# Three interleaved chains on one core: new orders without a common boundary, and products into an unused bank while PE waits

## The chip, the core and the metric

The kernel runs on one core of a Trainium2 chip. The metric is the device time of one execution in microseconds (us). Five engines run side by side, each in its own program order: PE (TensorE; its matmuls, and its weight loads, PEld, which overlap them), DVE (VectorE), ACT (ScalarE), POOL (GpSimd) and SP, which issues the DMAs. They meet only at semaphores. PE's clock is granted at one of two levels, 1.2 and 2.4 GHz; the profile gives the granted share (1.0 is 2.4 GHz, 0.5 is 1.2 GHz).

## The reference, cut to what matters

Two decoder layers of three sublayers each, on x of 128 sequences x 64 positions x 128 channels. Every sublayer adds to x what it makes of the normalised x.

```python
x = x + mamba_block(layernorm(x))            # in-projection, causal conv, selective scan, gated norm, MLP
x = x + advisor_xattn(layernorm(x), ctx)     # three gathered context rows a position, two softmaxes of 3
x = x + bitnet_ffn(layernorm(x))             # 8-bit activations, ternary weights, gelu, 128 -> 512 -> 128
x = x + conv_attn(layernorm(x))              # 16-head causal attention, conv over its output, attention again
x = x + xattn(layernorm(x), ctx, mask)       # 16-head attention over ctx
x = x + moe(layernorm(x))                    # 8 experts of 128 -> 256 -> 128, weighted by the top 2 gates
```

## The kernel before, in words

The 128 sequences are cut into 16 groups of 8 (`GROUPS`, `NB`); a group is four tiles of 128 rows (`T`, two sequences each). The work on one group is three chains, one after the other: chain A is the whole first layer (mamba block, advisor attention, FFN), chain B is the causal self-attention of the second layer (two passes of four tiles), chain C the output projection of B, the cross-attention and the eight experts. Each chain has PSUM banks of its own: `PA` (three banks), `PB` (two) and `PC` (three), so a chain can't start on the next group before it is through with the last one, and A(i), B(i-1) and C(i-2) run at the same time.

Each engine has its own generator for each chain (`chain_a`, `chain_b`, `chain_c`), which stops at a `yield` between pieces of work. The order in which an engine takes the pieces is written out in the table `ORDER`, one string of the letters A, B, C for each engine; PE's has 124 letters, of DVE's 106 letters 41 are A, 26 B and 39 C. `interleave` makes three new generators for each step i and takes a piece of the chain that the next letter names. So the program has these stages:

- head: chain A of group 0 alone, with the preparation of the weights in between (`setup`)
- fill: A(1) with B(0), by the strings `fill_...`
- fourteen periods: A(i), B(i-1), C(i-2) for i = 2 to 15, each time by the same string; a period ends when all three chains have ended
- drain: B(15) with C(14), by `drain_...`
- tail: C(15) alone

Names used below: `xB` is what A hands to B (it is A's last piece, made from the products L1669 of the FFN in `PA`), `h` and `fh` are the normalised inputs of A and B, L1514 and L1678 turn them on PE. L1908 is an expert's second product (`PC`), L1225 on DVE adds it to the output tile `acc` (`acc` has one such step for each expert), L1212 makes the hidden half of an expert on DVE. L1488 and L1787 are the first two steps of C on PE: they turn `cx`, the result of B, and project it. L1775 weighs the values with the probabilities (in B with `PB`, in C with `PC`), L1837 makes C's scores, L1848 turns C's probabilities. L1581 and L1585 are the gate norm and the output projection of the mamba block.

```python
            for i in range(2, groups):
                interleave(ORDER["tensor"], {"A": chain_a(i), "B": chain_b(i - 1), "C": chain_c(i - 2)})
```

Of the kernel before, what the change touches and what calls it, by code (L numbers as in the profile page):

```python
# [10 lines left out]
ALU = mybir.AluOpType  # L11
# [3 lines left out]
P = 128  # L15
# [5 lines left out]
N = T * P  # L21
GROUPS = BATCH // NB
H = 16
HD = D // H
# [20 lines left out]
    "pool": "ABCAAAAAABBCCAAA",  # L45
    "vector": ("ABABACACBCBBAAABACBAACABAABCACCACBABACCCBBCCCABAACBBBCABCCCBCCABCCCBACCACBACBCAACCBACCBCAA"
               "AACAACAACAAABACA"),
    "scalar": ("CABAABAAABCBBAACABBACCBCBAACCBBACCCBABCCAABAABCCBCBABBBCABBACBACBAACCCBABCCACBBCACAACBAABA"
               "AAAA"),
    "tensor": ("CCABABBABACBACBBCBCAABBACBABCABCBCBABCCBCABABCBCCABABABCBACCBCBBCACABBBCCBCBAACBCCBCCBBCBC"  # L50
               "BCABCABCBCCBACAACAABCBCCBACAAAAAAA"),
    "fill_pool": "ABABAAABAAAAA",
    "fill_vector": "ABBABBBAABAABAABAAABAABAABAABBAABABABBBBAAABABAAABBAAAAAAAAAABAABAB",
    "fill_scalar": "BABBBBAABBAAAABAAABABABABBAAABAABBBAABBBABBAAABBAABBABAAAABAAAAABB",
    "fill_tensor": ("BABBBBAABBABABBABABABABABBABBBABABAABABABBABBABBBAABBBBAABBBABAAABABBAAAABAAAABBB"),
    "drain_pool": "CBBCBC",
    "drain_vector": "BCCCBCBBBCBBCCCCBBCCCBBCCBCBCCCBCBCBBBCCCBCCBCBCCCBCCCBCBCCBCCCBC",
    "drain_scalar": "CCCCBCCBBBBCCBBBCBCCBBCCBBCCCBCBBBBBBCBBCCCBCBCBBCCBCBCBBC",
    "drain_tensor": ("CCCCBCCBBBBCBCBBCBBCBCBCCBBCBBCCBBBCBCCBCBCCBBBBBCCBBBCCCBCBCBCBCBCBCBCCBCBCBCBBCBCBCBCC"),
# [36 lines left out]
def program(nc, a, out, groups=GROUPS):  # L96
    ctx = ExitStack()
    with ctx:
# [258 lines left out]
        def interleave(order, chains):  # L357


            for chain in chains.values():  # L360
                next(chain)
            for which in order:
                if which in chains:
                    next(chains[which], None)

        def alone(chain):

            for _ in chain:
                pass

        def until(chain, label):

            for at in chain:
                if at == label:
                    break
# [135 lines left out]
        def _(pool):  # L511
# [117 lines left out]
            interleave(ORDER["fill_pool"], {"A": chain_a(1), "B": chain_b(0)})  # L629
            for i in range(2, groups):  # L630
                interleave(ORDER["pool"], {"A": chain_a(i), "B": chain_b(i - 1), "C": chain_c(i - 2)})
# [1319 lines left out]
```

## Time and profile before

| | |
|---|---|
| time, median of 3 runs | 2515.18 us (2514.28 to 2519.87) |
| the profiled execution: its time / the span in its trace | 2514.34 / 2512.5 us |
| busy, PE / DVE / ACT / POOL | 2141.3 / 1885.7 / 1150.1 / 459.8 us |
| granted PE clock, mean over the span | 0.909 |
| head and fill / fourteen periods / drain and tail | 275.7 / 2007.1 / 229.7 us |

A time is that of a whole execution; the span runs from the first to the last instruction of the program, so 1.8 us lie outside it. Busy times of engines overlap. The five stages are read off the trace where their first and last instructions stand.

### The profile page before, as it was taken

The numbers are of one execution on the slowest core, as the hardware profiler recorded it, in microseconds if no ns is written. First come the engines' busy times: TensorE is split into PE (matmuls) and PEld (weight loads), VectorE is DVE, ScalarE is ACT, GpSimd is POOL, SyncE is SP. The second block draws the span as 40 slices with busy tenths as digits, with TensorE's granted clock in tenths as the row PEclk, the third lists the DMA queues.
The fourth block names the chain that finished last, engine by engine and source line by source line (L and its number), as shares of the span: only waits on it lengthen the run. The fifth ranks groups of instructions, "written<-read, shape, count | busy, mean of one in ns | idle before, by whom it ended". The sixth has DMA issues, their size and how long they took to land.

```text
span 2512.5 us, 71183 instructions
## 1 busy us (share of the span) xinstructions
PE 2141.3 (85%) x30394; PEld 1599.2 (64%) x30410; DVE 1885.7 (75%) x6077; ACT 1150.1 (46%) x2019; POOL 459.8 (18%) x948
## 2 busy tenths in 40 slices
PE   3467898989989898998989898998989899897867
PEld 2344676766667676766767676666767676675655
DVE  5455778787887888788787878788788878876444
ACT  2143545546454544545354554645454454544321
POOL 3121112111221212212211211122121211220000
PEclk7677799999999999999999999999999999998877
DMA  4000000000000000000000000000000000000000
GB/s 112 7 5 8 2 15 6 15 6 8 8 6 15 6 15 6 15 6 2 15 6 15 6 15 6 8 9 6 15 6 15 6 15 6 2 4 6 4 6 5
DMA packets 64045, 27.35 MB, mean 11 GB/s; under 512 B 32601, under 2 KB 62625, under 8 KB 63729
## 3 DMA queue, kind: packets, MB, share of 16 engines
q1 hardware_dynamic: 61568, 22.35, 3.5%
q8 instruction: 239, 3.92, 0.6%
q10 hardware_dynamic: 2160, 0.45, 0.1%
q14 instruction: 78, 0.63, 0.1%
HBM read 18.60 MB, written 4.19 MB: 9 GB/s over the span
## 4 chain that ended last, share of the span: by engine, by line
PE 57%; DVE 24%; ACT 10%; issue 6%; POOL 2%; SPq 1%; DMA 0%; another core or an unknown queue 0%; DVEq 0%; POOLq 0%
PE PC L1908 7%; PE PB L1775 4%; PE PA L1595 3%; DVE acc L1225 2%; PE PA L1581 2%; PE PA L1600 2%; DVE nmx L1051 2%; PE PB L1720 2%; PE PB L1742 2%; PE PC L1775 2%; PE PC L1848 2%; PE PB L1761 2%; PE PB L1711 2%; PE PC L1880 2%; PE PB L1732 2%
## 5 line engine op out<-in xcount | busy, mean ns | idle before, releaser
L1908 PE MATMUL PC<-mw,room_hidden 128*128 128x128 f32 x2048 | 259.4, 280 | 2.1 <-DVE acc L1225 2.0
L1908 PEld LDWEIGHTS PC<-mw,room_hidden 128*128 128x128 f32 x2048 | 241.5, 192 | 13.1 <-issue 5.0
L537 POOL TENSOR_TENSOR rs<-var,mhalf 128x8 f32<-128x8 f32 (+1 forms) x64 | 75.6, 1181 | 879.4 <-DVE var L775 366.6
L1051 DVE TENSOR_REDUCE nmx<-PB 128x16 f32<-128x1024 f32 x128 | 156.0, 1219 | 60.7 <-PE PB L1720 60.6
L1378 ACT ACTIVATE room_turn<-PB 128x512 f32<-128x512 f32 x256 | 138.9, 595 | 106.8 <-PE PB L1742 106.2
L1775 PE MATMUL PB<-Vx,room_turn 128*64 128x54 f32 x4096 | 162.2, 238 | 25.2 <-ACT room_turn L1378 25.2
L1225 DVE SCALAR_TENSOR_TENSOR acc<-PC,cwt,acc 128x128 f32<-128x128 f32 x512 | 143.8, 343 | 52.9 <-PE PC L1908 52.5
L1775 PEld LDWEIGHTS PB<-Vx,room_turn 128*64 128x64 f32 x4096 | 144.8, 151 | 52.9 <-ACT room_turn L1378 41.6
L1435 ACT ACTIVATE room_hidden<-PC,mb 128x512 f32<-128x512 f32 x128 | 87.6, 685 | 134.9 <-PE PC L1882 134.8
L1374 ACT ACTIVATE shift<-PB 16x256 bf16<-16x256 bf16 x128 | 47.9, 374 | 198.3 <-PE PB L1726 197.6
L1416 ACT ACTIVATE room_prob<-room_prob 128x512 f32<-128x512 f32 x128 | 77.7, 631 | 85.0 <-DVE room_prob L1133 85.0
L1720 PEld LDWEIGHTS PB<-room_keys 32*64 32x64 f16 x4096 | 67.2, 107 | 76.2 <-issue 57.1
L584 POOL TENSOR_TENSOR prod<-O,sc 128x192 f32<-128x192 f32 x128 | 60.8, 511 | 289.3 <-DVE sc L955 289.3
L1256 ACT ACTIVATE room_cturn<-PC 128x512 f32<-128x512 f32 x128 | 69.6, 594 | 89.7 <-PE PC L1848 87.8
L1212 DVE TENSOR_SCALAR room_hidden<-PC,mb 128x512 f32<-128x512 f32 x128 | 95.3, 744 | 9.5 <-PE PC L1882 9.2
L1880 PE MATMUL PC<-bhh,mw1h 128*128 128x512 f16 x256 | 102.2, 399 | 0.1
L1732 PE MATMUL PB<-shift,pick 80*128 80x256 bf16 x512 | 81.1, 283 | 24.7 <-ACT shift L1374 24.7
L1881 PE MATMUL PC<-bhl,mw1h 128*128 128x512 f16 x256 | 101.1, 395 | 0.0
L1882 PE MATMUL PC<-bhh,mw1l 128*128 128x512 f16 x256 | 100.8, 394 | 0.0
L1124 DVE TENSOR_TENSOR room_prob<-PC,maskE 128x512 f32<-128x512 f32 x128 | 87.4, 683 | 17.5 <-PE PC L1837 17.5
L1742 PE MATMUL PB<-room_keys 32*64 32x64 f16 x4096 | 96.6, 199 | 4.7
L1720 PE MATMUL PB<-room_keys 32*64 32x64 f16 x4096 | 96.0, 198 | 4.7
(365 smaller groups left out, 5289.6 us busy)
## 6 DMA issues: line engine op xcount, KB each, us to landing
xin<-in_x_dram SPq DMA_DIRECT2D x16, 256.0 KB, 3.0
ctxn<-in_ctx_dram SPq DMA_DIRECT2D x16, 256.0 KB, 3.1
out_dram<-acc SPq DMA_DIRECT2D x16, 256.0 KB, 2.3
idsb<-in_itok_BxS_dram SPq DMA_DIRECT2D x32, 64.0 KB, 2.6
maskE<-in_mask_Bx1xSxS_ff_dram SPq DMA_DIRECT2D x16, 128.0 KB, 2.3
room_cturn<-in_L_ffn_W_dram SPq DMA_DIRECT2D x1, 1024.0 KB
room_hidden<-in_L_ffn_W_dram SPq DMA_DIRECT2D x2, 256.0 KB
w_in<-in_L_attn_W_in_dram ACTq DMA_DIRECT2D x1, 274.0 KB, 3.3
```

The source lines that it names most:

```text
L1051: v.tensor_reduce(nmx[:, t % 2, :], PB[:, :, :].rearrange("p k (a s) -> p (k a) s", s=S), AX.X, ALU.max, negate=True).then_inc(sig("shift_ ...
L1212: v.tensor_scalar(hid[:, e % 2, 1, :], PC[:, 1, :], mb1[:, 2 * e + 1:2 * e + 2], 0.0, ALU.add, ALU.max).then_inc(sig("hid_dve"), 1)
L1225: ins = v.scalar_tensor_tensor(acc[:, t, :], PC[:, 2, t * P:t * P + P], cwt[:, t, e - 1:e], acc[:, t, :], ALU.mult, ALU.add)
L1378: act.activation(PT[:, t % 2, q, :, :].rearrange("p a s -> p (a s)"), PB[:, q, :], ACT.Exp).then_inc(sig("PT_ready"), 1)
L1720: ins = mm(PB[S * b:S * b + S, j % 2, at:at + S], augT[rows_, t, 0, c_, S * b:S * b + S], augT[rows_, t, 1, c_, S * b:S * b + S], start=Fa ...
L1732: mm(PB[:, j % 2, at:at + 256], pick[:, j, :], shift[:, t % 2, :], start=(j < 2), stop=False, skip_group_check=True)
L1742: ins = mm(PB[S * h2:S * h2 + S, j % 2, at:at + S], augT[rows_, t, 1, 2 * cc + h2, S * b:S * b + S], augT[rows_, t, 0, 2 * cc + h2, S * b: ...
L1775: ins = mm(dst[S * b:S * b + S, VW * a_:VW * a_ + 3 * VW], src[:, t % 2, j % 2, 2 * (j // 2) + cc, S * b:S * b + S], vals[:, at:at + 3 * V ...
L1880: mm(PC[:, c_, :], hi, bhh[:, :], start=True, stop=False)
L1881: mm(PC[:, c_, :], hi, bhl[:, :], start=False, stop=False)
L1882: mm(PC[:, c_, :], lo, bhh[:, :], start=False, stop=True).then_inc(sig("w1_ps"), 1)
L1908: ins = mm(PC[:, 2, tile(t)], hid[:, e % 2, c_, tile(t)], mw2[:, 2 * e + c_, :], start=(c_ == 0), stop=(c_ == 1))
```

## The change

`interleave` goes, and with it the common boundary: `flow` makes one endless generator for each chain (`stream`: chain A of groups 1 to 15, B of groups 0 to 15, C of groups 0 to 14), and `follow` takes a piece of the stream that the next letter names. The strings of `ORDER` are all new. They have the same number of letters a period, but the letters are shifted against the pieces: the fill has one more piece of A on PE, ACT and POOL and two on DVE, two more of B on DVE, two of C on PE and one on DVE and ACT; the drain has as many fewer. So the first pieces of the next A, B and C stand at the end of a period.

On PE, `follow`, `until` and `alone` call `rest` between pieces in the head, fill, drain and tail. `rest` issues as many products as the next digit of `WARM` says, each of a 128x128 identity with itself repeated over 512 columns, bf16, written into a bank that no chain uses at that time and that nobody reads: 56 in the head, 71 in the fill, 43 in the drain, 72 in the tail, 242 in all. None stands in the fourteen periods. To free a bank for it in the head, three turned weights (`cvT`) move to other banks, and DVE copies them out with two instructions in place of one.

```diff
 ORDER = {
-    "pool": "ABCAAAAAABBCCAAA",
+    "pool": "BCAAABAABACCAAAA",
...
+WARM = {
+    "head": "910006000870000130000240020000390100000",
+    "fill": "000024100002003800000011002003000000002000000000000003080125062000108010000000311000",
+    "drain": "00000404200010002250000022000002001000000081000020000000000000000000000000220000100000",
+    "tail": "009400401937025036040160611000000000000000",
 }
...
-        def interleave(order, chains):
...
-            for chain in chains.values():
+        def stream(chain, first_, last):
...
+            for i in range(first_, last):
+                yield from chain(i)
...
+        def follow(order, streams, rest=lambda: None):
...
+            for which in order:
+                rest()
+                next(streams[which], None)
...
+        def flow(chain_a, chain_b, chain_c):
...
+            streams = {"A": stream(chain_a, 1, groups), "B": stream(chain_b, 0, groups), "C": stream(chain_c, 0, groups - 1)}
...
-                v.tensor_scalar(cvT[:, :, :], PC[:, 2, 0:384].rearrange("p (a b) -> p a b", a=3), HD ** -0.5, None, ALU.mult)
+                v.tensor_scalar(cvT[:, 0:2, :], PB[:, 0, 256:512].rearrange("p (a b) -> p a b", a=2), HD ** -0.5, None, ALU.mult)
+                v.tensor_scalar(cvT[:, 2, :], PC[:, 0, 384:512], HD ** -0.5, None, ALU.mult)
...
+            def resting(stage, dst, columns):
...
+                counts = iter(WARM[stage])
...
+                def rest():
+                    for _ in range(int(next(counts, "0")) * N // columns):
+                        mm(dst, identb[:, :], identb[:, :].unsqueeze(1).broadcast_to([P, columns // P, P]), start=True, stop=True)
...
-            interleave(ORDER["fill_tensor"], {"A": chain_a(1), "B": chain_b(0)})
-            for i in range(2, groups):
-                interleave(ORDER["tensor"], {"A": chain_a(i), "B": chain_b(i - 1), "C": chain_c(i - 2)})
-            interleave(ORDER["drain_tensor"], {"B": chain_b(groups - 1), "C": chain_c(groups - 2)})
-            alone(chain_c(groups - 1))
+            alone(head, rest)
+            streams = flow(chain_a, chain_b, chain_c)
+            follow(ORDER["fill_tensor"], streams, resting("fill", PC[:, 0, :], N))
+            for _ in range(2, groups):
+                follow(ORDER["tensor"], streams)
+            follow(ORDER["drain_tensor"], streams, resting("drain", PA[:, 2, :], N))
+            alone(chain_c(groups - 1), resting("tail", PA[:, 2, :], N))
```

Three places of the orders follow. Lines of the changed kernel are numbered otherwise: L1940 there is L1908 here, L1520 is L1488, L1546 is L1514, L1819 is L1787, L1710 is L1678, L1807 is L1775, L1613 and L1617 are L1581 and L1585, L1244 is L1225, L1231 is L1212, L1039 is L1020, L1030 is L1011.

**The boundary on DVE**, from the last pieces of A's FFN to the start of the next period: `room_chan` is the 8-bit hidden tile of the FFN, `rc` and `cx` the last normalisation of B. First before, then the changed kernel.

```order
L1225 SCALAR_TENSOR_TENSOR acc<-PC,cwt,acc 128x128 x4
L1011 TENSOR_SCALAR room_chan<-room_seg 128x512 x3
L1071 RECIPROCAL rc<-PB 128x16
L1073 TENSOR_TENSOR cx<-PB,rc 128x128
L1011 TENSOR_SCALAR room_chan<-room_seg 128x512
L1225 SCALAR_TENSOR_TENSOR acc<-PC,cwt,acc 128x128 x4
L1020 SCALAR_TENSOR_TENSOR xB<-PA,asc,xb 128x128 x4
```

```order
L1030 TENSOR_SCALAR room_chan<-room_seg 128x512 x4
L1231 TENSOR_SCALAR room_hidden<-PC,mb 128x512
L1244 SCALAR_TENSOR_TENSOR acc<-PC,cwt,acc 128x128 x4
L1090 RECIPROCAL rc<-PB 128x16
L1092 TENSOR_TENSOR cx<-PB,rc 128x128
L1039 SCALAR_TENSOR_TENSOR xB<-PA,asc,xb 128x128 x4
...
L1050 TENSOR_SCALAR fh<-xB,fmv,frs 128x128 x4
L1244 SCALAR_TENSOR_TENSOR acc<-PC,cwt,acc 128x128 x4
```

The four pieces of the FFN now stand together; behind them come the hidden half of the last expert, the sum of the last but one and `cx`, and then `xB`. The sum of the last expert is gone from this place: it stands behind the next `h` and `fh`.

**The boundary on PE**, from the last product of B (L1775) to the start of the next A and B. First before, then the changed kernel.

```order
L1775 MATMUL PB<-Vx,room_turn 64x54 x16
L1663 MATMUL PA<-identb,room_chan 128x128 x4
L1908 MATMUL PC<-mw,room_hidden 128x128 x8
L1663 MATMUL PA<-identb,room_chan 128x128 x4
...
L1669 MATMUL PA<-f2T,room_chan 128x128 x8
L1488 MATMUL PC<-ident,cx 128x128 x4
L1787 MATMUL PC<-owT,bhT 128x128 x4
L1514 MATMUL PA<-ident,h 128x128 x4
L1678 MATMUL PB<-ident,fh 128x128 x4
L1522 MATMUL PA<-w_in,hT 128x128 x4
```

```order
L1807 MATMUL PB<-Vx,room_turn 64x54 x16
L1695 MATMUL PA<-identb,room_chan 128x128 x8
...
L1701 MATMUL PA<-f2T,room_chan 128x128 x8
L1940 MATMUL PC<-mw,room_hidden 128x128 x8
L1520 MATMUL PC<-ident,cx 128x128 x4
L1546 MATMUL PA<-ident,h 128x128 x4
L1819 MATMUL PC<-owT,bhT 128x128 x4
L1710 MATMUL PB<-ident,fh 128x128 x4
L1554 MATMUL PA<-w_in,hT 128x128 x4
```

In both, rows that only alternate L1663 with L1669 (L1695 with L1701) are left out. The last product of the experts moves from between the FFN's steps to behind them, and C's projection from ahead of the turning of `h` to behind it.

**The gate norm on PE**, in the middle of the mamba block. First before, then the changed kernel.

```order
L1567 MATMUL PA<-identb 128x1
L1573 MATMUL PA<-room_mix 64x64 x32
L1726 MATMUL PB<-identb,shs 128x128 x2
L1837 MATMUL PC<-room_hidden 64x64 x32
L1732 MATMUL PB<-shift,pick 128x256 x4
L1742 MATMUL PB<-room_keys 64x64 x32
L1837 MATMUL PC<-room_hidden 64x64 x32
L1775 MATMUL PB<-Vx,room_turn 64x54 x16
L1581 MATMUL PA<-ones,room_gate 128x128 x8
L1585 MATMUL PA<-w_out,room_chan 128x128 x8
L1711 MATMUL PB<-causalb,identb 128x512 x2
```

```order
L1869 MATMUL PC<-room_hidden 64x64 x32
L1599 MATMUL PA<-identb 128x1
L1605 MATMUL PA<-room_mix 64x64 x32
L1758 MATMUL PB<-identb,shs 128x128 x2
L1869 MATMUL PC<-room_hidden 64x64 x32
L1764 MATMUL PB<-shift,pick 128x256 x4
L1774 MATMUL PB<-room_keys 64x64 x32
L1613 MATMUL PA<-ones,room_gate 128x128 x8
L1617 MATMUL PA<-w_out,room_chan 128x128 x8
L1807 MATMUL PB<-Vx,room_turn 64x54 x16
L1743 MATMUL PB<-causalb,identb 128x512 x2
```

C's first scores (L1837, now L1869) move up ahead of the scan's products, and B's weighing of the values (L1775, now L1807) moves from ahead of the gate norm to behind the output projection.

## Rows read from the trace of the kernel before

**Rows 1.** The page: PE's busy time, and its granted clock in 40 slices.

```profile
PE 2141.3 (85%) x30394; PEld 1599.2 (64%) x30410; DVE 1885.7 (75%) x6077; ACT 1150.1 (46%) x2019; POOL 459.8 (18%) x948
...
PEclk7677799999999999999999999999999999998877
```

**Rows 2.** Busy times by stage: stretch, length, engines' busy us, then granted clock.

```profile
38.30:143.40 105.10, 44.92 (x306) 29.85 (x307) 61.83 (x241) 20.99 (x34) 17.56 (x24) 0.61 0.04 9
143.40:275.70 132.30, 99.27 (x1320) 67.79 (x1321) 75.02 (x239) 52.38 (x90) 23.30 (x51) 0.73 0.03 6
275.70:2282.80 2007.10, 1812.63 (x26568) 1363.77 (x26581) 1622.73 (x5231) 1002.39 (x1764) 392.84 (x812) 0.95 0.04 9
2282.80:2412.50 129.70, 105.46 (x1572) 80.25 (x1572) 69.71 (x198) 41.68 (x79) 7.83 (x15) 0.83 0.02 5
2412.50:2512.50 100.00, 66.61 (x584) 50.42 (x584) 44.55 (x131) 21.85 (x38) 2.97 (x6) 0.69 0.01 3
```

**Rows 3.** Timeline of DVE (start us, us): one instruction of A, twelve periods apart.

```profile
416.14 0.16 DVE L775 TENSOR_SCALAR var<-mv 128x4 f32<-128x4 f32 x1
...
2135.75 0.16 DVE L775 TENSOR_SCALAR var<-mv 128x4 f32<-128x4 f32 x1
```

**Rows 4.** Timeline of PE at one boundary; in brackets idle time before and its releaser.

```profile
1410.17 1.14 PE L1775 MATMUL PB<-Vx,room_turn 128*64 128x54 f32 x32 [0.27 <-ACT room_turn L1378]
...
1411.99 2.00 PE L1908 MATMUL PC<-mw,room_hidden 128*128 128x128 f32 x16
...
1417.32 1.16 PE L1787 MATMUL PC<-owT,bhT 128*128 128x128 f32 x8 [0.69 <-ACT bhT L1256]
1421.08 1.10 PE L1514 MATMUL PA<-ident,h 128*128 128x128 f32 x4 [2.60 <-DVE h L779]
1422.11 1.24 PE L1678 MATMUL PB<-ident,fh 128*128 128x128 f32 x4
```

**Rows 5.** Timeline of DVE at the same boundary.

```profile
1407.67 0.74 DVE L1212 TENSOR_SCALAR room_hidden<-PC,mb 128x512 f32<-128x512 f32 x1
...
1413.18 0.42 DVE L1011 TENSOR_SCALAR room_chan<-room_seg 128x512 bf16<-128x512 f32 x1
1414.03 1.13 DVE L1225 SCALAR_TENSOR_TENSOR acc<-PC,cwt,acc 128x128 f32<-128x128 f32 x4 [0.43 <-PE PC L1908]
1416.33 1.13 DVE L1020 SCALAR_TENSOR_TENSOR xB<-PA,asc,xb 128x128 f32<-128x128 f32 x4 [1.17 <-PE PA L1669]
```

**Rows 6.** Busy times by stretch, as in group 2: behind that boundary.

```profile
1421.00:1431.00 10.00, 9.92 (x62) 6.68 (x62) 7.90 (x32) 5.11 (x8) 3.28 (x6) 0.83 0.00 0
```

**Rows 7.** Timelines of DVE (one row) and PE around the gate norm.

```profile
1453.81 0.69 DVE L1124 TENSOR_TENSOR room_prob<-PC,maskE 128x512 f32<-128x512 f32 x1 [1.00 <-PE PC L1837]
...
1456.58 1.87 PE L1775 MATMUL PB<-Vx,room_turn 128*64 128x54 f32 x32
1459.42 3.96 PE L1581 MATMUL PA<-ones,room_gate 128*128 128x128 f32 x16 [0.97 <-ACT room_gate L1310]
```

**Rows 8.** Timeline of PE in the tail: products of 512 columns, 16 bit, at either clock.

```profile
2481.27 0.63 PE L1880 MATMUL PC<-bhh,mw1h 128*128 128x512 f16 x1
2481.70 0.63 PE L1881 MATMUL PC<-bhl,mw1h 128*128 128x512 f16 x1
...
2485.10 0.38 PE L1880 MATMUL PC<-bhh,mw1h 128*128 128x512 f16 x1
2485.31 0.38 PE L1881 MATMUL PC<-bhl,mw1h 128*128 128x512 f16 x1
```

**Rows 9.** Timeline of PE in the tail: steps of the cross-attention and the projection behind it.

```profile
2436.99 1.96 PE L1775 MATMUL PC<-cVx,room_cturn 128*64 128x54 f32 x32 [2.38 <-ACT room_cturn L1256]
...
2445.46 1.96 PE L1775 MATMUL PC<-cVx,room_cturn 128*64 128x54 f32 x32 [2.38 <-ACT room_cturn L1256]
...
2462.92 2.07 PE L1787 MATMUL PC<-ewo,bhT 128*128 128x128 f32 x8 [0.69 <-ACT bhT L1256]
```

**Rows 10.** Timeline of DVE in the head: the wait for the weights.

```profile
38.28 0.69 DVE L671 TENSOR_REDUCE fabs<-room_hidden 128x1 f32<-128x512 f32 x1 [2.62 <-DMA mb<-in_L_ffn_b_dram]
```

More of the change, by code:

```diff
@@ L44 @@
 ORDER = {
-    "pool": "ABCAAAAAABBCCAAA",
[L46 to L59, printed above, removed]
+    "pool": "BCAAABAABACCAAAA",
@@ L355, in first, with alone, until @@
             return isinstance(i, int) and i == 0
-        def interleave(order, chains):
-            for chain in chains.values():
+        def stream(chain, first_, last):
[7 more added lines that the diff above has]
+            streams = {"A": stream(chain_a, 1, groups), "B": stream(chain_b, 0, groups), "C": stream(chain_c, 0, groups - 1)}
+            for chain in streams.values():
                 next(chain)
[L362 to L366, printed above, removed]
+            return streams
+        def alone(chain, rest=lambda: None):
             for _ in chain:
-                pass
-        def until(chain, label):
+                rest()
+        def until(chain, label, rest=lambda: None):
             for at in chain:
+                rest()
                 if at == label:
@@ L1236, in _ @@
             alone(head)
-            interleave(ORDER["fill_vector"], {"A": chain_a(1), "B": chain_b(0)})
-            for i in range(2, groups):
-                interleave(ORDER["vector"], {"A": chain_a(i), "B": chain_b(i - 1), "C": chain_c(i - 2)})
-            interleave(ORDER["drain_vector"], {"B": chain_b(groups - 1), "C": chain_c(groups - 2)})
+            streams = flow(chain_a, chain_b, chain_c)
+            follow(ORDER["fill_vector"], streams)
+            for _ in range(2, groups):
+                follow(ORDER["vector"], streams)
+            follow(ORDER["drain_vector"], streams)
             alone(chain_c(groups - 1))
@@ L1443, in _ @@
             alone(head)
[L1444 to L1447 removed]
+            streams = flow(chain_a, chain_b, chain_c)
+            follow(ORDER["fill_scalar"], streams)
+            for _ in range(2, groups):
+                follow(ORDER["scalar"], streams)
+            follow(ORDER["drain_scalar"], streams)
             alone(chain_c(groups - 1))
@@ L1909, in chain_c @@
                     ins.then_inc(sig("w2_ps"), 1)
-            head, rest = chain_a(0), setup()
+            head, weights = chain_a(0), setup()
+            rest = resting("head", PC[:, 2, :], N)
             for label in ("A08", "A14", "A18"):
-                until(head, label)
-                next(rest, None)
-            alone(head)
-            interleave(ORDER["fill_tensor"], {"A": chain_a(1), "B": chain_b(0)})
-            for i in range(2, groups):
-                interleave(ORDER["tensor"], {"A": chain_a(i), "B": chain_b(i - 1), "C": chain_c(i - 2)})
-            interleave(ORDER["drain_tensor"], {"B": chain_b(groups - 1), "C": chain_c(groups - 2)})
-            alone(chain_c(groups - 1))
+                until(head, label, rest)
+                next(weights, None)
+            alone(head, rest)
+            streams = flow(chain_a, chain_b, chain_c)
+            follow(ORDER["fill_tensor"], streams, resting("fill", PC[:, 0, :], N))
+            for _ in range(2, groups):
+                follow(ORDER["tensor"], streams)
+            follow(ORDER["drain_tensor"], streams, resting("drain", PA[:, 2, :], N))
+            alone(chain_c(groups - 1), resting("tail", PA[:, 2, :], N))
 _INS = ['x', 'ctx_1024', 'itok_BxS_0_7', 'itok_BxS_0_4092', 'mask_Bx1xSxS2_ff0', 'L0_attn_norm1_w', 'L0_attn_W_in',
```

32 lines of the change are left out of this document (23 added, 9 removed).

## Prediction, made before the changed kernel ran

> **What bounds the kernel now.** I read the page first. PE is busy for 85% of the span, more than any other engine, and its granted clock is lower at both ends of the run than in the middle [rows 1]. The reader is to see two different kernels in these rows: a middle that runs at nearly full clock, and ends that don't.
>
> The busy times by stage put numbers on that [rows 2]. The fourteen periods take 2007.10 us, 143.4 us each, with PE busy 1812.63 us (129.5 us a period) at a clock of 0.95. Twelve periods lie between the two rows of DVE, (2135.75 - 416.14) / 12 = 143.3 us, so every period is alike [rows 3]. The ends are the rest: head from 38.3 us on, fill, drain and tail have clocks of 0.61, 0.73, 0.83 and 0.69, and PE is idle for 60, 33, 24 and 33 us in them.
>
> So two things can shorten the run: a shorter period, which counts fourteen times, and a faster clock or fewer waits at the ends, which count once. A period holds 143.4 - 129.5 = 13.9 us in which PE does nothing; no order can take more than that and what the clock costs.
>
> Inside a period I looked for the waits of PE. The longest is at the boundary: PE has done C's projection, L1787, and then waits 2.60 us for A's `h` [rows 4]. The chain behind it is on DVE: the last piece of the FFN ends at 1413.60, then comes the sum of the last expert, then 1.17 us of waiting for PE's FFN products, then `xB` at 1416.33 [rows 5]. PE's products were late because L1908, 2.00 us of work, stood between them [rows 4].
>
> **The change, part by part.** All terms are against the profiled execution's own time, 2514.34 us (span 2512.5 and 1.8 outside it); it lies 0.8 us under the median of the runs shown, which is no difference.
>
> *The boundary, fourteen times.* DVE now does four FFN pieces in a row, then a hidden half (0.74), a sum (1.13) and `cx` (two small instructions; I put them at 0.5, under half of the sum's 1.13), then `xB`. The hidden half no longer stands ahead of the FFN's maxima, which gives 0.74 us, and with L1908 behind the FFN PE's products no longer hold `xB`. From 1413.60 - 0.74 = 1412.86 the three end at about 1415.2: `xB` starts 1.1 us sooner [rows 5]. But PE's new order gives most of that back. L1787 stood in the wait for `h`, where it was free; now it stands between `h` and `fh` and costs its 1.16 us there [rows 4]. B's turned input comes at 1422.11 - 1.1 + 1.16, no sooner than now. What is left is DVE's: the sum of the last expert, 1.13 us, goes from ahead of `xB` into gaps behind `fh`, and I count 0.3 us for it.
>
> The wait for `h` itself gets L1908's 2.00 us to fill it, so PE stands still for less time in one piece. Behind the boundary the clock is 0.83 over 10 us in which PE is busy for 9.92 us [rows 6]; at full clock the same work would take 9.92 x 0.17 = 1.7 us less. I take a third of it, 0.5 us: `h` comes only 1.1 us sooner and L1787 no longer stands ahead of it, so a wait of about two us stays.
>
> *The gate norm, fourteen times.* C's scores come sooner, so DVE's wait of 1.00 us for them goes, and what L1581 waits for follows on DVE and comes up to 1 us sooner. Against it, L1775 (1.87 us here) leaves its place, where it covered most of the time before L1581, and goes behind L1585 [rows 7]. B's next tile then waits for it. Lower bound: 1.0 us gained. Upper bound: nothing comes sooner and L1775 is paid in full, 1.9 us lost. I take zero, between the two and nearer the gain by DVE's row.
>
> Other moves within a period have the same answer, zero: they shift pieces by one or two places, and the work of each engine is the same. Sum of a period: -0.3 - 0.5 + 0 = -0.8 us, x 14 = **-11 us**. The bounds are -(2.60 + 1.7) = -4.3 us, when the wait and the slow clock behind it go altogether (-60), and +1.9 us (+27).
>
> *The products, once.* A product of 512 columns follows the last after 2481.70 - 2481.27 = 0.43 us at the low clock and after 0.21 us at the high one [rows 8]. 242 of them are 51 us of PE at the high clock and 104 at the low one, in 150 us of idle time. They cost nothing where the wait covers them. In the tail, seven stand before L1775, in a wait of 2.38 us [rows 9]: 1.5 us at the high clock fit, 3.0 at the low one don't, and L1775 would be late by the difference.
>
> What they can give is the clock. PE's busy time times the missing share of the clock is what the low clock costs PE: 44.92 x 0.39 = 17.5 in the head, 99.27 x 0.27 = 26.8 in the fill, 105.46 x 0.17 = 17.9 in the drain, 66.61 x 0.31 = 20.6 in the tail [rows 2]; 83 us in all. That would be the gain if all of it were on the path and all of it went.
>
> How much is on the path I worked out for the tail, where one chain runs alone. The step between two weighings is 2445.46 - 2436.99 = 8.47 us, and in it PE's turning of the probabilities lies beside DVE and ACT; L1775 does not. It takes 1.96 us against 1.14 at the boundary [rows 4, 9]: 0.82 x 4 = 3.3 us. The projections of the same size as L1787, three of them, take 2.07 us against 1.16: 0.9 x 3 = 2.7; sixteen more such products behind the normalisation, twice that size: 1.8. Six products of an expert at 0.43 in place of 0.21: 1.3. Together 9.1, less 1 us for products that are too long for their wait: -8, which is 0.39 of 20.6. The fill and the drain hold two chains and PE is busier in them, so I take the same share: -10.5 and -7. In the head PE is busy for only 43% of the time, and DVE waits for the weights until 38.28 us anyway [rows 10]: a quarter, -4.5. Sum **-30 us**; bounds -62 (0.75 of the 83, PE's busy share in the fill, taken for all) and +35 (no rise of the clock, below).
>
> The clock answers to this kind of work in the trace: the first pair of products at the low clock and the second at the high one belong to one unbroken run of PE's work [rows 8]. The Trainium skill speaks against so large a term: its page "TensorE: Matmul & The Clock Gate", Part 1, says that for modelling the ramp penalty is under 1% of a typical span. By that, an estimate from the page, the ends could give 25 us at most where these rows give 83. This kernel pays more often than once, since its clock is at 0.61 to 0.83 over 467 us.
>
> *The rest costs nothing.* DVE's second copy of `cvT` is one small instruction in the head, where PE and DVE wait for each other; without that cover it is some 0.3 us, once. The pieces that the fill takes over, the drain no longer has.
>
> Sum: 2514.34 - 11 - 30 = **2473 us**.
>
> **The rivals.**
>
> *The period drops by the whole wait.* The clock behind the boundary rises to full (-1.7) and the wait for `h` shrinks by as much again: -3.4 a period, -48, with the ends 2514.3 - 48 - 30 = 2436. For it: 13.9 us of idle PE in a period, and a stretch at 0.83. Against it: L1787's new place.
>
> *The ends give little.* PE's low clock lies beside waits for DVE and ACT, and only the tail's 8 us and half of the drain's 7 are on the path: -12. 2514.3 - 12 - 11 = 2491. For it: in the head PE is busy for less than half of the time. Against it: in the fill it is busy for 75%. That would be the page's rule, under 1%, at work.
>
> *No gain: the gate norm.* L1775 behind L1585 costs its 1.87 us in every period, 26 us, and the boundary gives nothing; the ends' 30 us are used up: 2510. It decides from 2.1 us a period on.
>
> *Slower: the products don't raise the clock.* The change then does not do what it says, and each product takes 0.43 us. The wait above is overrun by 0.6 us, the shorter ones by more; if each of the 242 overruns by a third of its 0.43, that is 35 us, and less what the period gives, 11, the time is 2514.3 + 35 - 11 = 2538. It ends above the kernel before when the overrun passes 11 us. Against it: the rise in [rows 8].
>
> **How the numbers follow.** Forecast 45%, the large drop 21%, little from the ends 20%, the gate norm 5%, no rise 9%. A measurement of this kernel tells 0.2%, 5 us, from no change. Faster by more: 45 + 21 + 20 = 86, and one of the gate norm's five: 87. Within: 4. Slower: 9. The range runs from 2420, below the large drop by half of what its ends could still give, to 2510, where the gate norm's case ends; left out are the slower case and some of the lowest.
>
> **What would show it.** In the trace of the changed kernel: the period from the same instruction of DVE (142.6 us, or 140 in the second case, 143.4 or more in the others); the clock of head, fill, drain and tail (about 0.75, 0.9, 0.95 and 0.9; the old ones if the products do nothing); L1775 of the tail at 1.14 us; the step there at 7.6 us in place of 8.47; and the wait before A's `h` at the boundary (2.2 us or less) with the clock behind it. The forecast is wrong if the period moves by more than 2 us either way, or if the clock rises and the ends don't shorten.

## The result, and the profile after

The changed kernel takes 2475.36 us (median of 4 runs, 2470.88 to 2475.77) against 2515.4 us for the kernel before on the same chip: a ratio of 0.9834, 95% interval 0.9816 to 0.9851. It is 40 us faster; 2473 was forecast. The sum came out, but not as it was made up.

The profiled execution took 2470.88 us with a span of 2469.1; it is the fastest of the four, the others took 2475.07 us and more, so its trace shows some 4 us more gain than the median does. On its page PE is busy for as long as before [rows 1], 2138.6 us against 2141.3, though 242 products were added, and the low clock at the two ends [rows 1] is mostly gone. In the middle there are more slices at 8 than before.

```profile
PE 2138.6 (87%) x30636; PEld 1576.1 (64%) x30652; DVE 1900.0 (77%) x6078; ACT 1140.0 (46%) x2019; POOL 457.2 (19%) x948
...
PEclk8799899898999989899999989999998999999999
```

The busy times by stretch, with the columns of [rows 2]: the head, the fill, twelve periods, and all that follows the start of the last period. The clock of the fill went from 0.73 to 0.96, and its length from 131.9 to 118.6 us between the same two instructions of A (the stretch of [rows 2] starts and ends some 4 us later). The twelve periods are at 0.95, as before.

```profile
38.30:137.00 98.70, 49.68 (x346) 30.71 (x347) 59.81 (x229) 20.99 (x34) 14.38 (x20) 0.74 0.05 11
137.00:255.60 118.60, 94.58 (x1341) 59.39 (x1342) 72.86 (x232) 50.14 (x87) 23.89 (x52) 0.96 0.03 7
398.50:2115.50 1717.00, 1545.30 (x22777) 1163.16 (x22788) 1404.63 (x4489) 851.71 (x1512) 335.80 (x696) 0.95 0.04 9
2115.50:2469.00 353.50, 304.40 (x4178) 218.59 (x4178) 234.21 (x719) 134.82 (x244) 39.89 (x79) 0.96 0.02 5
```

Twelve periods are 1717.0 / 12 = 143.1 us each, against 143.3 [rows 3]. They are no longer alike, though each issues the same instructions. The timeline of DVE (start, duration) shows the instruction of [rows 3] at the first and last period and at two in between, one of 1398.87 - 1258.74 = 140.1 us and one of 145.5:

```profile
255.57 0.16 DVE L794 TENSOR_SCALAR var<-mv 128x4 f32<-128x4 f32 x1
...
1258.74 0.16 DVE L794 TENSOR_SCALAR var<-mv 128x4 f32<-128x4 f32 x1
...
1398.87 0.16 DVE L794 TENSOR_SCALAR var<-mv 128x4 f32<-128x4 f32 x1
...
1544.34 0.16 DVE L794 TENSOR_SCALAR var<-mv 128x4 f32<-128x4 f32 x1
...
2115.52 0.16 DVE L794 TENSOR_SCALAR var<-mv 128x4 f32<-128x4 f32 x1
```

These rows split the gain. The first period starts at 255.57 in place of 271.9: 16 us. Thirteen periods later the lead is 2135.75 - 2115.52 = 20.2 us, so thirteen periods gave 4. Most of it lies in one place: the three periods from 1258.74 on take 426.7 us, while the next three (1685.40 to 2115.52), with lengths of 143, 146 and 141 us, take 430.1, which is what three periods took before, too (1275.40 to 1705.48). What follows took 353.6 us in place of 376.8: 23 us.

At the boundary, PE's timeline (in brackets the wait before an instruction) answers to [rows 4]. The wait for `h` is 2.31 us in place of 2.60, and the projection, which stands behind it now (L1819), takes 1.92 us in place of 1.16:

```profile
1396.40 2.05 PE L1940 MATMUL PC<-mw,room_hidden 128*128 128x128 f32 x16 [0.18 <-ACT room_hidden L1455]
...
1401.19 1.24 PE L1546 MATMUL PA<-ident,h 128*128 128x128 f32 x4 [2.31 <-DVE h L798]
1402.23 1.92 PE L1819 MATMUL PC<-owT,bhT 128*128 128x128 f32 x8
1403.94 0.83 PE L1710 MATMUL PB<-ident,fh 128*128 128x128 f32 x4
```

On DVE the boundary did what the order said: `xB` follows without the wait of 1.17 us of [rows 5].

```profile
1393.91 0.43 DVE L1030 TENSOR_SCALAR room_chan<-room_seg 128x512 bf16<-128x512 f32 x1 [0.18 <-ACT room_seg L1367]
1394.25 0.74 DVE L1231 TENSOR_SCALAR room_hidden<-PC,mb 128x512 f32<-128x512 f32 x1
1394.91 1.12 DVE L1244 SCALAR_TENSOR_TENSOR acc<-PC,cwt,acc 128x128 f32<-128x128 f32 x4
...
1396.44 1.12 DVE L1039 SCALAR_TENSOR_TENSOR xB<-PA,asc,xb 128x128 f32<-128x128 f32 x4
```

But the ten us behind this boundary have the clock of [rows 6], 0.83:

```profile
1401.00:1411.00 10.00, 9.80 (x70) 7.57 (x70) 8.92 (x37) 5.49 (x9) 3.88 (x8) 0.83 0.10 28
```

Around the gate norm (PE, answering to [rows 7]) two waits have grown: 1.63 us ahead of C's second scores, where it was 0.77 before (first row), and 1.45 us ahead of L1613, where it was 0.97, since B's weighing (L1807) stands behind:

```profile
1455.88 0.78 PE L1837 MATMUL PC<-room_hidden 32*64 32x64 f16 x32 [0.77 <-DVE room_prob L1124]
```

```profile
1436.72 0.78 PE L1869 MATMUL PC<-room_hidden 32*64 32x64 f16 x32 [1.63 <-DVE room_prob L1143]
...
1440.26 3.95 PE L1613 MATMUL PA<-ones,room_gate 128*128 128x128 f32 x16 [1.45 <-ACT room_gate L1330]
...
1446.54 1.14 PE L1807 MATMUL PB<-Vx,room_turn 128*64 128x54 f32 x32
```

The clock is low here as well, before the change (first row) and after it, and the gate norm's product takes 3.96 us before [rows 7] and 3.95 after:

```profile
1456.00:1466.00 10.00, 8.97 (x112) 7.93 (x112) 9.49 (x21) 3.81 (x7) 1.39 (x1) 0.66 0.01 2
```

```profile
1437.00:1447.00 10.00, 8.48 (x106) 7.68 (x101) 8.20 (x16) 4.75 (x8) 1.02 (x1) 0.66 0.01 2
```

In the tail, PE's weighing takes 1.14 us in place of 1.96 and its step is 2409.31 - 2401.89 = 7.42 us in place of 8.47 [rows 9]; the projection takes 1.16 in place of 2.07.

```profile
2401.89 1.15 PE L1807 MATMUL PC<-cVx,room_cturn 128*64 128x54 f32 x32 [1.32 <-ACT room_cturn L1276]
...
2409.31 1.14 PE L1807 MATMUL PC<-cVx,room_cturn 128*64 128x54 f32 x32 [1.75 <-ACT room_cturn L1276]
...
2422.86 1.16 PE L1819 MATMUL PC<-ewo,bhT 128*128 128x128 f32 x8 [0.47 <-ACT bhT L1276]
```

So two questions were left: whether the products or the new orders shortened the ends, and why the new orders did so little for the periods.

### The profile page after: what moved, and what is told of

It reads as the page before. It is cut to its first block, busy times and chain, and to the rows that moved or that the text cites. A ratio compares the mean times of both kernels' runs of the same rounds, so it can differ in the third digit from the quotient of the medians.

```text
span 2469.1 us, 71668 instructions
## 1 busy us (share of the span) xinstructions
PE 2138.6 (87%) x30636; PEld 1576.1 (64%) x30652; DVE 1900.0 (77%) x6078; ACT 1140.0 (46%) x2019; POOL 457.2 (19%) x948
## 3 DMA queue, kind: packets, MB, share of 16 engines
q8 instruction: 241, 3.95, 0.7%
## 4 chain that ended last, share of the span: by engine, by line
PE 55%; DVE 26%; ACT 10%; issue 5%; POOL 2%; SPq 1%; DMA 0%; DVEq 0%; POOLq 0%
PE PC L1940 6%; PE PB L1807 4%; PE PA L1627 3%; DVE acc L1244 3%; PE PB L1752 3%; PE PA L1632 2%; DVE nmx L1070 2%; PE PA L1613 2%; PE PC L1807 2%; PE PB L1743 2%; PE PB L1774 2%; ACT room_seg L1367 2%; PE PB L1793 2%; PE PC L1912 2%; PE PC L1819 2%
## 5 line engine op out<-in xcount | busy, mean ns | idle before, releaser
L1940 PE MATMUL PC<-mw,room_hidden 128*128 128x128 f32 x2048 | 258.2, 279 | 4.1 <-ACT room_hidden L1455 2.5
L1940 PEld LDWEIGHTS PC<-mw,room_hidden 128*128 128x128 f32 x2048 | 239.6, 192 | 17.3 <-issue 7.7
L1807 PEld LDWEIGHTS PB<-Vx,room_turn 128*64 128x64 f32 x4096 | 137.3, 144 | 67.9 <-ACT room_turn L1398 40.5
L1807 PE MATMUL PB<-Vx,room_turn 128*64 128x54 f32 x4096 | 154.2, 231 | 14.9 <-ACT room_turn L1398 14.8
L1244 DVE SCALAR_TENSOR_TENSOR acc<-PC,cwt,acc 128x128 f32<-128x128 f32 x512 | 143.3, 342 | 19.9 <-PE PC L1940 19.9
L1090 DVE RECIPROCAL rc<-PB 128x16 f32<-128x16 f32 x128 | 32.6, 255 | 112.3 <-PE PB L1807 112.1
L1752 PEld LDWEIGHTS PB<-room_keys 32*64 32x64 f16 x4096 | 66.2, 105 | 73.5 <-issue 54.7
L1394 ACT ACTIVATE shift<-PB 16x256 bf16<-16x256 bf16 x128 | 47.9, 374 | 127.1 <-PE PB L1758 125.2
L1276 ACT ACTIVATE bhT<-PC 128x512 f32<-128x512 f32 x64 | 38.2, 597 | 147.7 <-PE PC L1825 87.1
L554 POOL TENSOR_TENSOR brs<-bvar,mhalf 128x4 f32<-128x4 f32 x32 | 32.2, 1007 | 379.3 <-DVE bvar L1114 379.3
L1743 PE MATMUL PB<-causalb,identb 128*128 128x512 bf16 x256 | 77.2, 383 | 27.6 <-DVE cx L1092 12.6
L1774 PEld LDWEIGHTS PB<-room_keys 32*64 32x64 f16 x4096 | 69.7, 111 | 49.0 <-issue 29.8
```

The source lines that it names most:

```text
L554: pool.tensor_tensor(dst, src, mhalf[:, 0:k], ALU.pow).then_inc(sig(done), 1)
L1244: ins = v.scalar_tensor_tensor(acc[:, t, :], PC[:, 2, t * P:t * P + P], cwt[:, t, e - 1:e], acc[:, t, :], ALU.mult, ALU.add)
L1276: act.activation(dst, src, ACT.Copy).then_inc(sig(done), 1)
L1743: mm(PB[:, q, :], identb[:, :], causalb[:, :].unsqueeze(1).broadcast_to([P, 8, S]), start=True, stop=False, skip_group_check=True)
L1752: ins = mm(PB[S * b:S * b + S, j % 2, at:at + S], augT[rows_, t, 0, c_, S * b:S * b + S], augT[rows_, t, 1, c_, S * b:S * b + S], start=Fa ...
L1774: ins = mm(PB[S * h2:S * h2 + S, j % 2, at:at + S], augT[rows_, t, 1, 2 * cc + h2, S * b:S * b + S], augT[rows_, t, 0, 2 * cc + h2, S * b: ...
```

## The experiments

All were timed beside the kernel before, which had a median of 2514.4 to 2515.4 us each time. "Period" is the mean of the twelve between the instructions of [rows 3], read from the stretch's length; the clock is that of the same stretch. An added product is one more like those of `rest`; nobody reads it.

| kernel | time, us | ratio to before, 95% interval | period, us | clock |
|---|---|---|---|---|
| before | 2515 | | 143.3 | 0.95 |
| changed | 2475.4 | 0.9834 [0.9816, 0.9851] | 143.1 | 0.95 |
| no products | 2502.9 | 0.9953 [0.9939, 0.9967] | 143.3 | 0.95 |
| products in drain and tail only | 2482.4 | 0.9884 [0.9868, 0.9901] | 143.1 | 0.95 |
| changed, 17 products a period | 2435.2 | 0.9693 [0.9679, 0.9706] | 139.9 | 0.98 |
| the same, all of 32 rows | 2500.0 | 0.9942 [0.9923, 0.9961] | 142.2 | 0.96 |
| changed, 9 products at the boundary | 2438.1 | 0.9693 [0.9681, 0.9706] | 140.8 | 0.97 |
| changed, projection first | 2439.5 | 0.9709 [0.9693, 0.9726] | 140.8 | 0.97 |
| no products, projection first | 2467.7 | 0.9806 [0.9792, 0.9821] | 140.8 | 0.97 |
| changed, weighing ahead of the gate | 2480.1 | 0.9858 [0.9843, 0.9872] | 143.4 | 0.95 |
| before, 9 products at the boundary | 2512.2 | 0.9987 [0.9978, 0.9996] | 143.2 | 0.96 |
| before, 24 products a period | 2480.6 | 0.9862 [0.9847, 0.9877] | 140.7 | 1.00 |
| projection first and 8 products a period | 2435.3 | 0.9685 [0.9673, 0.9698] | 140.3 | 0.98 |
| projection first and 20 products a period | 2420.1 | 0.9621 [0.9607, 0.9634] | 139.1 | 0.99 |

**The products taken out.** All four strings of `WARM` are empty.

> The changed kernel with its new orders, but none of the 242 products. Theory 1, the products raise the clock and that is what shortened the ends: the clock of head, fill, drain and tail falls back to about 0.6, 0.75, 0.85 and 0.7, the tail's weighing (L1775 before, here one of 64x54 x16) takes 1.96 us again and not 1.14, the periods stay at 143.1 us, and the time is 2475 + 30 = 2505 us. Rival, the new orders of fill and drain shorten the ends and the products only lie in the waits: 2480 us or less.

2502.9 us, 27.5 above the changed kernel: theory 1. The stretches (fill, twelve periods, the rest) show the old clocks, and that the new orders alone had already taken some us from the ends: 127.1 us for the fill in place of 131.9, and 370.2 us from the start of the last period on in place of 376.8. Of these 6.6 us, 1.9 lie in the last period itself, 140.1 us from one start of B to the next in place of 142.0.

```profile
140.70:267.80 127.10, 94.23 (x1262) 64.93 (x1266) 72.90 (x231) 49.94 (x86) 23.74 (x52) 0.73 0.03 7
411.80:2130.90 1719.10, 1549.92 (x22788) 1163.02 (x22788) 1404.95 (x4490) 852.12 (x1512) 336.74 (x696) 0.95 0.04 9
2130.90:2501.00 370.10, 298.67 (x4064) 225.34 (x4063) 235.00 (x719) 135.41 (x244) 39.83 (x79) 0.86 0.02 5
```

PE's tail is that of before again, 1.96 us and a step of 8.46:

```profile
2425.57 1.96 PE L1802 MATMUL PC<-cVx,room_cturn 128*64 128x54 f32 x32 [2.38 <-ACT room_cturn L1271]
2434.03 1.96 PE L1802 MATMUL PC<-cVx,room_cturn 128*64 128x54 f32 x32 [2.38 <-ACT room_cturn L1271]
```

**Only the late products.** The strings "head" and "fill" are empty.

> The changed kernel with its products in drain and tail alone (115 of the 242). By theory 1 with the gain spread as the starts of the periods showed (16 us up to the first period, 23 us behind the last), it stands 20 us under the kernel without products and 14 us above the changed kernel: 2490 us. Rival, the head's and the fill's products bring nothing because DVE waits for the weights there: 2475 us, as the changed kernel.

2482.4 us: 20.5 us below no products, 7 above the changed kernel. The late products gave what was expected of them; head and fill gave 7 by the times. By the trace the first period starts 12.1 us later without them (267.7 against 255.6), and some of that came back behind the periods (349.8 against 353.5 us).

**Products in the periods too.** A fifth string, followed in each of the fourteen periods, with 5, 3 and 9 at three letters.

```diff
-                follow(ORDER["tensor"], streams)
+                follow(ORDER["tensor"], streams, resting("period", PA[:, 2, :], N))
```

> The changed kernel and in each of its periods 17 products more, written into the third bank of chain A: 5 ahead of C's second scores (a wait of 1.63 us), 3 ahead of the gate norm (1.45 us), 9 ahead of the turning of A's h (2.31 us). Theory 2, what the new orders give in a period is taken by stretches of low clock behind these three waits (71.8 us of PE's busy time in all periods lies beyond what it were at full clock, against 42.9 before): the clock of the periods goes from 0.95 to 0.98 or more and each is 2 to 3 us shorter, so 2440 us. Rival, the period is set by DVE and the chains' waits, and PE's low clock lies beside them: 143 us a period again, 2475 us, or up to 2500 where the products overrun their waits by 1.5 us a period.

2435.2 us: theory 2, and more than it asked. The clock of the periods is 0.98 and each is 3.2 us shorter.

**The same with a quarter of the rows.** Products of the same 512 columns, made from 32 rows.

```diff
-                        mm(dst, identb[:, :], identb[:, :].unsqueeze(1).broadcast_to([P, columns // P, P]), start=True, stop=True)
+                        mm(dst, identb[0:32, :], identb[0:32, :].unsqueeze(1).broadcast_to([32, columns // P, P]), start=True, stop=True)
```

> The kernel with products at both ends and in the periods, every product made from 32 rows of the identity in place of 128 (nobody reads them): the same instructions at the same places, each as long on PE, with a quarter of the array's rows at work. If what counts is the clock, and the clock answers to how much of the array works, it stays where the kernel without products had it (0.91), and the time is that one's, 2503 us, or up to 2530 where each product then takes 0.43 us and overruns its wait. Rival, the products help in another way, by filling the waits and moving what stands behind them: 2435 us, as with full rows.

2500.0 us, as with no products at all (2502.9). This is what separates the clock from everything else that the products do, for the waits are filled in the same places. A row for one product of head and fill (min/median/max ns) first in the changed kernel, then here:

```profile
L1510 PE MATMUL PC<-identb x127: 378/380/635, 15.6 to 255.2; 128*128 128x512 bf16 x127
```

```profile
L1511 PE MATMUL PC<-identb x127: 374/626/629, 15.5 to 281.5; 32*128 32x512 bf16 x127
```

The same product takes 374 ns at the high clock, but most ran at the low one. In the tail the wait before the weighing is filled, and it still takes 1.96 us, with the old step:

```profile
2422.08 1.96 PE L1808 MATMUL PC<-cVx,room_cturn 128*64 128x54 f32 x32
...
2430.54 1.96 PE L1808 MATMUL PC<-cVx,room_cturn 128*64 128x54 f32 x32
```

And here is the price of products that don't raise the clock: the first period starts at 281.2 in place of 267.8, 13 us later than with none. The periods, where the waits are filled too, are 1.1 us shorter than with none, of the 3.4 that products with all rows give; their clock is 0.96, against 0.95 and 0.98.

**The boundary alone, two ways.** Nine products ahead of the turning of `h`; or, with no product in the periods, one letter moved in PE's string, so that the projection fills the wait:

```diff
-               "ACBCBCBCAABAACABCBCCBCAAAAAAAACCAC"),
+               "ACBCBCBCAABAACABCBCCBCAAAAAAAACCCA"),
```

> The changed kernel with the nine products a period ahead of the turning of A's h alone. Of the 40 us that all seventeen gave, theory 2 puts down to the boundary what lies at low clock behind it: two of the four stretches of a long period begin there (3.4 and 6.8 us), so about half: 2455 us. Rival, the gate norm alone makes the difference: 2475 us; or the boundary alone: 2437 us.

> The changed kernel with one letter of PE's order moved: C's projection (L1787 before, L1819 here) stands ahead of the turning of A's h again, in the wait of 2.31 us, and no longer between h and fh. By the step of the prediction that charges this place with the projection's 1.16 us a period, the period loses that: 1.16 x 14 = 16 us, 2459 us. Rival, B's fh has slack there, since the period is set elsewhere: 2475 us.

2438.1 and 2439.5 us, and the same period, 140.8 us. So the boundary makes 37 of the 40 us. The first forecast expected half of it, the second 16 us; both were too low. What the two have in common is the filled wait. The projection's place is different in them, so no cost of its 1.16 us between `h` and `fh` shows. A small one isn't excluded, since both kernels repeat four lengths in turn, and the four add up to 563.2 and 563.1 us: a difference that leaves this turn as it is wouldn't be seen. PE's timeline and two stretches with the projection first: a wait of 0.47 us, and full clock behind it in place of 0.83.

```profile
1530.43 1.16 PE L1819 MATMUL PC<-owT,bhT 128*128 128x128 f32 x8 [0.69 <-ACT bhT L1276]
1532.06 1.10 PE L1546 MATMUL PA<-ident,h 128*128 128x128 f32 x4 [0.47 <-DVE h L798]
1533.09 1.09 PE L1710 MATMUL PB<-ident,fh 128*128 128x128 f32 x4
```

```profile
403.30:2092.90 1689.60, 1528.61 (x22789) 1138.81 (x22788) 1400.75 (x4490) 850.59 (x1512) 339.77 (x696) 0.97 0.04 9
1532.00:1542.00 10.00, 9.65 (x67) 6.29 (x68) 9.82 (x41) 5.55 (x10) 4.20 (x9) 1.00 0.10 29
```

**The same letter without any product.**

> The new orders with the projection ahead of the turning of A's h, and no product anywhere. If the new orders carry a gain of 2 us a period that only the open wait at the boundary hides, it shows without any product: 2503 - 28 = 2475 us or less, the ends at their low clock. Rival, the products at the ends set the clock's pattern that the periods then keep, and without them the projection's place does nothing: 2500 us.

2467.7 us and again 140.8 us a period: 35 us below the new orders alone. It needs none of the products, neither in the periods nor at the ends.

**The weighing back ahead of the gate norm.** Two letters of PE's string change places ("BAB" to "BBA" there).

> The changed kernel with one letter of PE's order moved: B's weighing (L1775 before) stands ahead of the gate norm's product again, in its wait of 0.7 to 1.45 us, in place of behind the output projection. The prediction put this move at zero, between 1.0 us gained and 1.9 lost a period. If zero is right: 2475 us. If the wait it leaves open brings the clock down as at the boundary: 1 to 2 us a period, 2450 us. If the new place was the better one: 2485 us or more.

2480.1 us, 5 above the changed kernel, with intervals that overlap. In the traces 3.8 us of it lie in the first period (146.8 us in place of 143.0); later on three periods take 430.1 us in both kernels. So the weighing's place neither costs nor gives anything that shows in these periods. C's earlier scores, the other half of this term of the prediction, were not moved back.

**The old orders with their wait filled.** The kernel before, nine products ahead of `h`; then 24 products a period, in the waits around the gate norm as well. `fill_wait` is called ahead of each letter of PE's string with the letter's place; the table is that of the second kernel, the first has nine at place 2 alone.

```diff
+            def fill_wait(at):
+                for _ in range({1: 2, 2: 9, 33: 5, 35: 3, 38: 3, 40: 2}.get(at, 0)):
+                    mm(PA[:, 2, :], identb[:, :], identb[:, :].unsqueeze(1).broadcast_to([P, N // P, P]), start=True, stop=True)
```

> The kernel before, with its old orders and no products at the ends, and in each period nine products in its wait of 2.60 us ahead of A's h. Theory 2 in its sharper form, what holds the period at 143 us is the clock that falls in this wait, in the old order as in the new: 140 to 141 us a period, 2.5 to 3.4 us less, 2470 to 2480 us. Rival, the new orders had to come first, since with the old ones the boundary is held by the chain on DVE: 143.4 us a period, 2515 us.

> The kernel before, with its old orders, no products at the ends, and 24 products in each period: eleven around the projection and ahead of A's h, five ahead of C's second scores, three ahead of the gate norm, three and two in the waits behind it. With the boundary filled alone, the low clock came back 30 us later, in the gate region. If the clock is all that holds the old period, it falls to 139 to 140 us as under the new orders: 2515 - 14 x 3.7 = 2463 us. Rival, the old orders hold it by their waits too, and the new ones are worth some 2 us a period once the clock is up: 141.5 us, 2490 us.

The first gave 3 us, near the rival's 2515. Its stretches show why: the clock behind the boundary is 1.00, where it was 0.83 [rows 6], but at the gate norm it is at 0.66, as in the kernel before, and in the next period it is at 0.66 also a little behind the gate norm, where the kernel before, as far into the same period, has 1.00 (the single row). The twelve periods as a whole are at 0.96.

```profile
416.00:2134.80 1718.80, 1568.63 (x22885) 1165.44 (x22896) 1392.43 (x4489) 859.37 (x1512) 337.92 (x696) 0.96 0.04 9
1421.00:1431.00 10.00, 9.38 (x71) 6.00 (x71) 9.28 (x33) 5.70 (x9) 2.80 (x6) 1.00 0.01 2
1455.00:1465.00 10.00, 9.00 (x99) 7.96 (x100) 9.50 (x22) 3.67 (x6) 1.39 (x1) 0.66 0.01 2
1610.00:1620.00 10.00, 9.41 (x125) 5.56 (x121) 6.67 (x18) 3.29 (x6) 0.25 (x1) 0.66 0.01 2
```

```profile
1612.00:1622.00 10.00, 9.56 (x212) 6.78 (x210) 7.99 (x19) 5.57 (x9) 0.71 (x1) 1.00 0.02 3
```

With the waits around the gate norm filled too, the clock of the twelve periods is 1.00, the gate norm's product takes 2.43 us, and the old period comes to 140.7 us, between the two that were expected (139 to 140, and 141.5):

```profile
414.50:2102.80 1688.30, 1555.39 (x23065) 1136.70 (x23076) 1390.34 (x4489) 860.09 (x1512) 338.50 (x696) 1.00 0.04 10
```

```profile
1438.45 2.43 PE L1582 MATMUL PA<-ones,room_gate 128*128 128x128 f32 x16 [0.60 <-ACT room_gate L1311]
```

So with the clock up the old orders run a period 2.6 us faster than they did.

**Both edits, and more products.** The projection first, with eight products in the two waits of the gate region; then twelve more, in the waits that are left.

> Both edits that helped: C's projection ahead of the turning of A's h (the boundary's wait is filled by work that has to be done anyway), and the eight products a period in the waits ahead of C's second scores and the gate norm. If the two waits of the gate region still cost clock when the boundary's is filled: 1 us a period under the projection alone, 2425 us. Rival, with the boundary filled the clock of a period is up already: 2440 us.

> The kernel with the projection moved ahead of A's h and eight products a period, and twelve more: two each in the waits of 0.69 and 0.47 us that are left around the projection, three, three and two in the waits of 0.69, 0.74 and 0.80 us behind the gate norm, from where the last low stretches of a period start (3.4 and 6.8 us in turn). If these still cost clock: 1 us a period, 2420 us. Rival, products of 0.22 us in waits of 0.7 us delay what follows more than they give: 2435 to 2445 us.

With eight, 2435.3 us: no further than the products alone. With twenty, 2420.1 us, 95 below the kernel before and 55 below the changed one. The period is 139.1 us at a clock of 0.99, and at the boundary one wait of 0.26 us is left in PE's timeline:

```profile
400.20:2069.60 1669.40, 1555.07 (x23018) 1137.66 (x23028) 1400.92 (x4489) 850.32 (x1512) 339.30 (x696) 0.99 0.04 10
```

```profile
1513.97 0.59 PE L1511 MATMUL PA<-identb 128*128 128x512 bf16 x2
1514.82 1.16 PE L1820 MATMUL PC<-owT,bhT 128*128 128x128 f32 x8 [0.26 <-ACT bhT L1277]
1515.82 0.59 PE L1511 MATMUL PA<-identb 128*128 128x512 bf16 x2
1516.45 1.10 PE L1547 MATMUL PA<-ident,h 128*128 128x128 f32 x4
```

So the new orders, with the projection first, are worth 140.7 - 139.1 = 1.6 us a period once the clock is up in both (the filling products differ too, 24 and 20 a period), some 22 us over fourteen; with the clock as it was, 0.2 us at most.

## Why the prediction was right, and where it wasn't

**The products: right, in mechanism and size.** They were put at -30 us and gave 27.5. Head and fill were to give 15 and started the first period 12.2 us earlier (267.8 to 255.6). Drain and tail were to give 15, and what follows the start of the last period became 16.6 us shorter (370.2 to 353.6); counted from the last start of B, which leaves that period out, it is 18.6 (228.7 to 210.1). The clocks of head, fill, drain and tail were to be 0.75, 0.9, 0.95 and 0.9, and are 0.74, 0.96, 1.00 and 0.92. The weighing of the tail was to take 1.14 us and does; the step was to be 7.6 us and is 7.42. The share of 0.39 that was worked out in the tail and carried to the fill came out a little lower there: 127.1 to 118.6 is 8.5 us where 10.5 were forecast. That the clock is the cause was argued from [rows 8]; the products of 32 rows show it.

The rule that was weighed against this term, in the Trainium skill's "TensorE: Matmul & The Clock Gate", Part 1 (the ramp is under 1% of a typical span), stands here against 27.5 of 2502.9 us, 1.1%, for the ends alone: close to the 25 us that the prediction read out of it. Filling the periods' waits, with the projection moved, took another 55 us, and there the measurement decides. What the same page of the Trainium skill says under "HAM oscillation — how this bites in real kernels" is nearer to this kernel: a wait that comes back in every pass of a loop makes each pass start at the low clock, so that the price is paid per pass and not once. The trace agrees, with 0.83 behind the boundary before and after the change and 1.00 where the wait is filled.

**The new orders at the ends: missed.** They were put at zero, since what the fill takes over the drain no longer has. Without products, the first period starts 4.1 us earlier than before (267.8 against 271.9) and the stretch behind the last row is 6.6 us shorter (370.2 against 376.8): 10.7 of the 12.1 us that the new orders gave. Without the 1.9 us of the last period, 8.8 are left for the ends. Which of the moved pieces does it was not tried.

**The periods: the step that failed.** They were put at -0.8 us each, -11 in all. In the profiled execution they gave 0.2 to 0.3 each, some 4, and 3.4 of these lie in the three periods that take 426.7 us; where the lengths repeat, three take 430.1 us as before, so there the new orders gave nothing. Three parts went into the 0.8, and a fourth was left out.

- The chain on DVE: `xB` was to lose its wait for PE, and did. The 0.3 us that were counted for the moved sum can't be told from the rest.
- The clock behind the boundary was to give 0.5 us, because a wait of about two us (2.2 or less) would be less than 2.60. It was 2.31, and the clock behind it stayed at 0.83. The step reckoned with a gain in proportion to the wait. There is none: in this kernel the clock fell behind 2.31 us as it did behind 2.60, and stayed up behind 0.47 us, and behind the products.
- The projection was charged with its 1.16 us for standing between `h` and `fh`. No such charge shows: with the wait filled by products it stands there too, and the period is the same 140.8 us as with the projection first. What its move cost was the cover that it had been in the wait. The prediction counted that cover as free work, and didn't count it as what keeps PE busy. One letter back, and the period falls by 2.3 us.
- The clock at the gate norm was in no term, though the kernel before has it at 0.66 over ten us there, lower than behind the boundary. The gate norm's product takes 3.96 us at it, and 2.43 with all waits filled. The change left it as it was.

The rival "the period drops by the whole wait" named the right mechanism, at -3.4 us a period and 2436 us; the change as made doesn't reach it, since it leaves the wait open. With the wait filled the times are 2438 and 2439.5, but the period falls by 2.5 us there and not by 3.4, and the ends give more than its 30 us, so that its sum comes so close is luck.

**The gate norm: not contradicted.** It was put at zero. With the weighing moved back the time is 5 us higher, most of it in the first period, and three later periods take 430.1 us either way. The other half of the term was not tried.

So the total was met because one term was right, one was too large by 7 us or more, and one that was left out gave some 9. That these two cancel is luck.

## What to carry to other kernels

Price a wait of TensorE twice: for its own length, and for the work behind it that runs at the low clock. When an order is changed, ask first whether a wait that was covered by real work is now open; here one letter was worth 36 us, nearly as much as the whole change. And when waits recur, fill all of them before judging an order: with the boundary alone filled, the old order kept its low clock at the gate norm and got another low stretch behind it in some periods, and gained 3 us; with the waits there filled too, 34.

## What was not expected of the hardware

- Identical periods need not be equally long. In the changed kernel most run 143, 146 and 141 us in turn (143.05, 146.03, 141.04 the last three); in the one before, whose periods the prediction called alike on the strength of a mean, the first two run 144.2 and 142.6 and the others 143.2 to 143.5. One of 145.5 us has the clock at 0.66 over the ten us from 1455 on, 56 us after its start; as far into one of 140.1 us, from 1315 on, it is at 1.00.
- Kernels with different orders can settle on the same length. Where the lengths repeat, three periods take 430.1 us in the kernel before, in the changed one, in the one without products, with the weighing moved back, and in the old order with the boundary filled. Four take 563.1 or 563.2 us in the three kernels that have the boundary filled or the projection first under the new orders (2438.1, 2439.5 and 2467.7 us). That waits and work alone bring such different kernels within 0.1 us of each other is hard to believe; what holds them there was not tried. Until it is known, a period that doesn't move is weak evidence that an edit costs or gives nothing.
- A product of 32 rows and 512 columns takes 374 ns at the high clock, as one of 128 rows takes 380, and yet did not raise the clock: the granted clock of head and fill stayed at 0.60 and 0.73, against 0.74 and 0.96 with 128 rows.
- In the old order the clock is low at the gate norm, where no wait is longer than 0.97 us: 0.66 over ten us, with the boundary's wait of 2.60 us open and with it filled alike.
